# Short matmul groups inside long ones, and later rotation pieces, in a transformer layer on eight cores

### What is the reference?

```python
# x: 16 x 2048 x 1024, 16 heads of 64, FF = 4096
Q, K, V = x @ Wq.T, x @ Wk.T, x @ Wv.T          # split into heads
Q, K = rope(Q), rope(K)
probs = softmax(where(causal, Q @ K.T / 8, -inf))
attn = (probs @ V) @ Wo.T
x = layernorm(x + attn)
h = gelu(x @ binarize(w1).T + b1)               # binarize: mean |w| of a row times sign(w)
x = layernorm(x + h @ binarize(w2).T + b2)
```

### What does the change do?

The plan looks for a long group first. Once four matmuls of an 8-matmul group are out, one short group that is ready is placed whole before the fifth, in the other bank. The bank of a group is now the one not held by the open group, or, with none open, the other one than that of the last such group; semaphore counts follow from per-bank counts. `units` numbers groups in the order in which they end. The Q and K groups are due one step earlier, the sums A six steps later, the rotation pieces at ticks +6, +6, +9 in place of +4, +5, +8. At the start the load of Wv is asked for behind the second block of x, and the first rotation is flushed up to tick 9.

```diff
-            due, rel = first_step(P, b) - 13, (P - 1) * PER
+            due, rel = first_step(P, b) - 14, (P - 1) * PER
...
-        out.append((76 + 64 * q, 72 + 64 * q, ("A", q)))
+        out.append((82 + 64 * q, 78 + 64 * q, ("A", q)))
...
-            at(tick + 4, ("rope_cos", u))
-            at(tick + 5, ("rope_sin", u))
-            at(tick + 8, ("rope", u))
+            at(tick + 6, ("rope_cos", u))
+            at(tick + 6, ("rope_sin", u))
+            at(tick + 9, ("rope", u))
...
-    plan.append(("wv_load", 0, 0))
     for u in (("Q", 0, 0), ("K", 0, 0)):
         whole(u, 0)
     plan.append(("x_load", 0, 1))
+    plan.append(("wv_load", 0, 0))
     whole(("N", 0, 0), 0)
-    flush(8)
+    flush(9)
...
             if open_unit is None:
-                held = False
+                cands, held = [], False
                 for x in order:
                     if ready(*x, n) and not (held and x[2][0] in "QKV"):
-                        open_unit, i_mm = x[2], 0
-                        order.remove(x)
-                        break
+                        cands.append(x)
                     held = held or x[2][0] in "QKV"
-                if open_unit is None:
+                cands = [x for x in cands if unit_mms(x[2]) == 8] or cands
+                if not cands:
                     break
+                open_unit, i_mm, inner = cands[0][2], 0, False
+                order.remove(cands[0])
+            elif i_mm >= 4 and not inner and unit_mms(open_unit) == 8:
+
+                x = next((x for x in order if x[2][0] in "NBTA" and ready(*x, n)), None)
+                if x:
+                    inner = True
+                    made += unit_mms(x[2])
+                    whole(x[2], n)
...
+    bank_of, uses, running, last_bank = {}, [0, 0], [], 1
     for ev in plan:
...
+        if ev[2] == 0:
+            bk = 1 - (bank_of[running[-1]][0] if running else last_bank)
+            last_bank = last_bank if running else bk
+            bank_of[u] = (bk, uses[bk])
+            uses[bk] += 1
+            running.append(u)
+        if ev[2] == unit_mms(u) - 1:
+            running.remove(u)
             units[u] = len(units)
...
-                if i == 0 and n >= 2:
-                    e.wait_ge(SEM["fill_free%d" % (n % 2)], n // 2)
+                if i == 0 and bank_of[u][1] >= 1:
+                    e.wait_ge(SEM["fill_free%d" % bank_of[u][0]], bank_of[u][1])
```

More of the change, by code:

```diff
@@ L203, in make_plan @@
     at(NST - 12, ("x2f_load", 0))
-    open_unit, i_mm = None, 0
+    open_unit, i_mm, inner = None, 0, False
     credit = 0.0
     def emit_fill(n, count):
-        nonlocal open_unit, i_mm
+        nonlocal open_unit, i_mm, inner
         made = 0
@@ L432, in build_program @@
     units, qk_no, v_no, n_no, b_no = {}, {}, {}, {}, {}
+    bank_of, uses, running, last_bank = {}, [0, 0], [], 1
     for ev in plan:
-        if ev[0] == "fill" and ev[2] == 0:
-            u = ev[1]
-            units[u] = len(units)
[L437 to L444, removed]
+        if ev[0] != "fill":
+            continue
+        u = ev[1]
+        if ev[2] == 0:
[6 more added lines that the diff above has]
+            running.remove(u)
+            units[u] = len(units)
+            no = {"Q": qk_no, "K": qk_no, "V": v_no, "N": n_no, "B": b_no}.get(u[0])
+            if no is not None:
+                no[u] = len(no)
     qk_units = sorted(qk_no, key=qk_no.get)
@@ L453, in build_program @@
             last_use[(u[1], u[3] // 4)] = max(last_use.get((u[1], u[3] // 4), 0), units[u] + 1)
-    n_fill = len(units)
     def bank(u):
-        i = units[u] % 2
+        i = bank_of[u][0]
         return psF[:, i * 512:(i + 1) * 512]
@@ L710, in pe_prog @@
                 u, i = ev[1], ev[2]
-                kind, n = u[0], units[u]
+                kind = u[0]
                 ps = bank(u)
                 last = i == unit_mms(u) - 1
-                if i == 0 and n >= 2:
-                    e.wait_ge(SEM["fill_free%d" % (n % 2)], n // 2)
+                if i == 0 and bank_of[u][1] >= 1:
+                    e.wait_ge(SEM["fill_free%d" % bank_of[u][0]], bank_of[u][1])
                 if kind in "QK":
@@ L834, in pe_prog @@
                 elif n == 1:
-                    e.wait_ge(SEM["fill_free0"], (n_fill + 1) // 2)
-                    e.wait_ge(SEM["fill_free1"], n_fill // 2)
+                    e.wait_ge(SEM["fill_free0"], uses[0])
+                    e.wait_ge(SEM["fill_free1"], uses[1])
                 else:
@@ L889, in act_prog @@
                 e.copy(x2t[t % 2][:, hf * 512:(hf + 1) * 512], bank(u)).then_inc(
-                    SEM["fill_free%d" % (units[u] % 2)], 1)
-                e.wait_ge(SEM["fill_free%d" % (units[u] % 2)], units[u] // 2 + 1)
+                    SEM["fill_free%d" % bank_of[u][0]], 1)
+                e.wait_ge(SEM["fill_free%d" % bank_of[u][0]], bank_of[u][1] + 1)
                 e.sem_inc(SEM["t_ev"], 1)
@@ L929, in free @@
         def free(u):
-            return SEM["fill_free%d" % (units[u] % 2)]
+            return SEM["fill_free%d" % bank_of[u][0]]
         for ev in plan:
@@ L990, in dve_prog @@
                                 ALU.mult).then_inc(free(u), 1)
-                e.wait_ge(free(u), units[u] // 2 + 1)
+                e.wait_ge(free(u), bank_of[u][1] + 1)
                 e.tensor_tensor(nsq, prod[:, 0:1], prod[:, 1:2], ALU.max).then_inc(SEM["n_sq"], 1)
```

### What does the profiler show before the change?

How to read it: one execution, slowest core, us unless ns; L and a number is a source line. 1 busy time by engine, 2 the same in 40 slices (tenths; PEclk the granted TensorE clock), 3 DMA queues, 4 the chain that set the end, 5 groups by cost and what they waited for, 6 DMA issues and landing times.

```text
span 2314.9 us, 33463 instructions; the slowest of 8 cores (2284.6 to 2314.9 us)
## 1 busy us (share of the span) xinstructions
PE 1973.3 (85%) x9732; PEld 830.8 (36%) x9732; DVE 946.7 (41%) x1412; ACT 994.0 (43%) x1186; POOL 701.1 (30%) x725
## 2 busy tenths in 40 slices
PE   3877888777798888877876668899999999999998
PEld 1332333232333333332322224344444444444443
DVE  2466456765435554567676423221111212020303
ACT  0365665675565565656666523122213130304040
POOL 2254234534325543467676434200000000000000
PEclk8998898999899999989888889999999999999999
DMA  7243133334315231345445764520211111111101
GB/s 117 71 101 85 57 99 84 94 92 104 80 31 137 71 89 49 83 125 177 136 134 164 233 227 156 195 73 19 73 37 55 37 55 37 55 46 46 46 28 55
DMA packets 104223, 211.48 MB, mean 91 GB/s; under 512 B 15728, under 2 KB 48752, under 8 KB 102384
## 3 DMA queue, kind: packets, MB, share of 16 engines
q1 hardware_dynamic: 97568, 186.27, 24.4%
q0 software_dynamic: 6480, 23.07, 6.1%
HBM read 148.46 MB, written 67.11 MB: 93 GB/s over the span
## 4 chain that ended last, share of the span: by engine, by line
PE 65%; DVE 10%; issue 9%; DMA 7%; ACT 4%; POOL 2%; SPq 2%; DVEq 1%; ACTq 0%; POOLq 0%
PE psS L823 18%; PE psP L846 10%; PE psF L846 10%; PE psP L807 7%; PE psF L721 6%; PE psS L782 4%; PE psF L729 4%; PE psF L757 4%; ACT AR L868 3%; DMA AR<-AR 2%; DVE AR L940 2%; SPq L482 1%; PE psS L791 1%; DMA x_d<-AR 1%; DVE AR L1048 1%
## 5 line engine op out<-in xcount | busy, mean ns | idle before, releaser
L868 ACT ACTIVATE AR<-psS,cols 128x1024 bf16<-128x1024 f32 (+3 forms) x640 | 593.2, 981 | 411.3 <-PE psS L782 222.2
L918 ACT ACTIVATE AR<-psS,b1s,a 128x512 bf16<-128x512 f32 x256 | 199.0, 777 | 673.5 <-PE psS L823 673.5
L823 PE MATMUL psS<-AR 128*128 128x512 bf16 x2048 | 449.9, 380 | 0.0
L721 PE MATMUL psF<-AR 128*128 128x512 bf16 x1024 | 283.7, 412 | 97.8 <-DVEq L942 45.2
L807 PE MATMUL psP<-AR 128*128 128x512 bf16 (+3 forms) x1280 | 318.9, 376 | 18.8 <-DVE AR L1014 17.4
L823 PEld LDWEIGHTS psS<-AR 128*128 128x128 bf16 x2048 | 200.8, 98 | 243.0 <-issue 4.8
L782 PE MATMUL psS<-AR 64*128 64x512 bf16 (+3 forms) x1280 | 203.8, 376 | 66.1 <-ACT AR L868 49.9
L696 POOL TENSOR_SCALAR cols<-cols 128x1 f32<-128x1 f32 x32 | 7.0, 219 | 804.1 <-DVE cols L1115 804.1
L635 POOL TENSOR_TENSOR AR<-AR 128x512 bf16<-128x512 bf16 x128 | 136.1, 1063 | 335.9 <-DVE AR L940 335.8
L1105 DVE TENSOR_TENSOR AR<-psP,AR 128x1024 f32<-128x1024 f32 x16 | 19.6, 1224 | 516.2 <-PE psP L846 516.2
L846 PE MATMUL psP<-AR 128*128 128x512 bf16 x1024 | 224.5, 380 | 0.0
(11 more groups left out here) (71 smaller groups left out, 1678.8 us busy)
## 6 DMA issues: line engine op xcount, KB each, us to landing
AR<-AR SPq DMA_DIRECT2D x512, 32.0 KB, 1.9
AR<-w1p SPq DMA_DIRECT2D x32, 512.0 KB, 4.1
AR<-xs SPq DMA_DIRECT2D x32, 512.0 KB, 4.2
x_d<-AR SPq DMA_DIRECT2D x32, 512.0 KB, 2.9
AR<-w2p SPq DMA_DIRECT2D x32, 512.0 KB, 5.0
AR<-x_d SPq DMA_DIRECT2D x32, 512.0 KB, 4.4
y<-AR SPq DMA_DIRECT2D x32, 512.0 KB, 2.9
AR<-xp POOLq DMA_DIRECT2D x8, 1024.0 KB, 10.6
```

Source lines behind the costliest of these rows:

```text
L721: mm = e.matmul(ps, wqk[P % 2][kind == "K"][:, i * 128:(i + 1) * 128], x_fm[b][:, i * 512:(i + 1) * 512], start=(i == 0), stop=last)
L823: mm = e.matmul(psS[:, (fc % 4) * 512:(fc % 4 + 1) * 512], bw1[fc // 8][:, dc, (fc % 8) * 128:(fc % 8 + 1) * 128], src[:, :, dc, :], start ...
L868: e.activation(pt[n % NPT].rearrange("p (e q) -> p e q", q=512)[:, :, c0:512], psS[:, o:o + 1024].rearrange("p (e q) -> p e q", q=512)[:, ...
L918: e.activation(h_fm[fc], psS[:, (fc % 4) * 512:(fc % 4 + 1) * 512], AF.Gelu, bias=b1s[:, fc:fc + 1], scale=a1[:, fc:fc + 1]).then_inc(SEM[ ...
```

### How long did it take before?

| | us |
|---|---|
| median of 3 runs (2318.29 to 2448.4) | 2323.56 |
| the profiled execution | 2316.5 |
| its span, slowest core | 2314.9 |
| spans of the 8 cores | 2284.6 to 2314.9 |
| PE busy / DVE / ACT / POOL | 1973.3 / 946.7 / 994.0 / 701.1 |

### What did the forecast say?

The first 1400 us were taken as bound by TensorE's order of work and short waits. Savings of 73 + 9 + 15 us less 25 us coming back made 72 us, so 2251 us, range 2195 to 2315.

### Did it help?

The kernel now needs 2.6% less time.

Ratio of the time after to the time before: 0.9743, 95% interval 0.9719 to 0.9767, so the kernel became 2.6% faster. On the 2323.56 us of before that is 59.7 us less, about 2264 us. The timings of after are 2448.76, 2419.14, 2263.1 and 2261.28 us, with two further ones of 2259.22 and 2261.51 us; in the first two one die ran at a lower granted clock (0.86 and 0.88 on its cores), the kernel before had such runs too, and the ratio leaves them out, so that the plain median of the four, 2341.12 us, says little about the change.

A forecast was written before the change was run, and what follows sets the result against it.

The forecast's parts named there:

- faster by over 2%: Whole kernel: the outcome given chance 0.61, against 0.30 for within 2% and 0.09 for slower by over 2%.
- The main mechanism: TensorE, first 1400 us: a short group mid-long-group has four matmuls, about 1 us, either side, against waits of 1.3 to 2 us.
- two thirds of 109 us of bank waits go, 73 us: TensorE, first 1400 us: of 109 us waiting for VectorE to empty psF banks, two thirds go, 73 us.
- the later rotation lets the square go ahead, 9 us: GpSimd: the square passes a rotation piece awaiting its transfer; half of 18.0 us before the norm sums goes, 9 us.
- 17 slow stretches fewer, 15 us: TensorE after a pair of gaps: four matmuls took 1.91 us, not 1.04; some 17 fewer such stretches save 15 us.
- 25 us come back at the exponentials: Steps without enough filling are bound by the exponentials: 49.9 us of waits before, perhaps 25 us more.
- The way to the other side: Attention blocks begin with forced groups, scores wait about 1.5 us in each of 64, banks still wait: 2375 us.

The follow-up runs named there:

- the later ticks alone: Kernel before with sums A at 82, rotation at +6, +6, +9, Wv load behind x's second block, flush up to 9; Q and K still due 13 steps ahead: 0.9933.

### Why was the prediction right or wrong?

The forecast was 2251 us, 72 us below 2323.56, in a range of 2195 to 2315, with faster by over 2% the likeliest. The ratio of 0.9743 stands for 59.7 us, so the direction was right and the gain came out 12 us smaller than forecast. The main mechanism was right; the term of the sum that failed is that of the bank waits, where 73 us were to go and 49 went.

In what follows a bank is one of the two 512-column buffers (psF) that TensorE fills and another engine, mostly VectorE, empties (the eviction). Long groups are the 8-matmul ones of Q, K, V and the output projection (W); short ones are N (2 matmuls, norms of Q and K from their squares), B (1, spreads N's result), T (transposes) and A (sums of |w1|). Waits are TensorE's, summed over the span, as means of the eight cores of one profile. The mean core took 44.0 us less in the profiled pair. "The placing alone" is a kernel with the short groups inside long ones and the new bank rule, and every tick and load as before.

**The main cause, shown.** It is the place of the short group in the middle of a long one: half a long group on either side hides part of the eviction before it and part of its own. The placing and the bank rule alone took the kernel to 0.9793, 48 of the 59.7 us. With the short group after one matmul in place of four it took 0.9979 of the time before, after seven 0.9990: the position carries nine tenths of the placing's effect ((0.9979 - 0.9793) / (1 - 0.9793)). Waits for a bank were 145 us with four, 184 with one, where N and B waited (145.0 us before short groups), and 182 with seven, where the long groups waited (162.3 us). Long groups first and the new bank rule do not bring the gain by themselves, since they were the same in all three.

Against the kernel before, bank waits are only part of what the placing won. In its profile they fell by 15 us, N's wait for its square by 15.6 us, and TensorE's busy time by 12.8 us, since it worked less at the lower clock. N's gain was there with the short group after one and after seven matmuls too (3.3 and 2.8 us left), but there the banks took it back.

**The step "two thirds of 109 us of bank waits go, 73 us": mis-sized.** This is the step that failed. Counted in full, on the mean core, bank waits were 160 us, and 111 after: 49 us went, three tenths and not two thirds. Of its 109 us the forecast had 83 before long groups and 26 before short ones (norm sums and transposes), and let both shrink alike. Before long groups half went (117.8 to 60.1, 58 us). Before short groups the waits rose, from 42.1 to 51.0 us, and in the kernel with the placing alone to 67.4. The forecast had held about 1 us of matmuls on either side for nearly enough cover. In the rows of after the evictions themselves take 0.16 to 0.69 us, but VectorE takes them up in its turn: in one place about 3 us of other work stood before the two short reads that free B's bank, and the next long group waited 2.10 us. Part of the 49 us bought no time, as the steps on the exponentials and on what stays open say.

**The step "the later rotation lets the square go ahead, 9 us": right in size, wrong in cause.** The wait of N for its square fell from 18.0 to 6.4 us. But it fell to 2.4 us with the placing alone, and stayed at 20.9 us with the later ticks alone. So it is the late place of N that gives the square its time. The later rotation alone took 23 us off VectorE's own waits for the transfers that swap halves (37.9 to 14.7 us), which TensorE hardly felt: with the rotation put back early in the kernel after, the mean span was 2256.0 us against 2256.1, and the ratio 0.9775 [0.975, 0.9801] overlaps that of after.

**The step "17 slow stretches fewer, 15 us": right in size.** On the six cores whose matmul records are complete in both traces TensorE's busy time fell from 1965.1 to 1951.5 us for the same 9732 matmuls, 13.6 us. On these cores the time in which it worked at the lower of its two clock levels, 1.2 GHz against 2.4, fell from 184.9 to 151.0 us; half of these 34 us is 17 us. The stretches at the lower level were fewer by ten and not 17 (42.8 to 33.2), and each cost more than the 0.9 us assumed. The rows of after show the two levels: four matmuls took 1.91 us at a granted clock of 0.50, soon after an idle stretch of 5.99 us, and 1.03 us at 1.00 some 20 us further on. The granted clock of the slowest core's first 1400 us rose from 0.90 to 0.92. The Trainium skill, "TensorE: Matmul & The Clock Gate", section "Wait — 56ns, not 53.3ns?", gives 426.7 ns from start to start for 512 columns at the lower level and 215.7 ns at the upper. This case agrees on both: the four slow matmuls started 427 ns apart, and in the MLP 256 took 55.25 us, or 215.8 ns each.

**The step "25 us come back at the exponentials": too small, and one place was overlooked.** Scores waited 18.0 us more for ScalarE, the matmuls of probs times V, which wait mostly for VectorE to empty psP, 6.5 us more (20.5 to 27.0), and B 14.6 us more for the result of N, which was not forecast at all: 39 us in sum. The last of these is absent with the placing alone (4.5 us), small with the later ticks but without the placing (7.8 us), and present in the kernel after with the rotation early (18.9 us). That points to the earlier due date of Q and K, which both of the first lack, but it was not tried by itself.

**Not in the sum:** the sums A. Asking for them six ticks later took away their 8.1 us wait, and alone gave 0.9974. On the mean core the measured terms are then 49 (banks), 12 (square), 14 (clock) and 8 (sums A) less 39, which is 44, as the profiled pair shows.

**The way to the other side** (blocks that begin with forced groups, the scores waiting 1.5 us in each of 64, 2375 us) did not come about: the scores' wait for the rotation was 13.3 us before and 16.1 us after, in two places both times. Its price was not worked out either: 64 times 1.5 us is 96 us, which gives about 2420 us and not 2375.

What stays open: the placing with all other changes of after gave half a per cent more than the placing alone (0.9743 against 0.9793, the intervals apart by only 0.0003). Which tick holds it is not settled beyond the 0.26% of the sums A measured by themselves. In the profiles bank waits fell from 145 to 111 us between these two, yet all waits stayed (293.5 and 295.4 us), and the mean core gained 2.0 us. About half of the half per cent seems to be that the slowest core came closer to the mean one: over the executions behind the ratios it lay 16 us above it with the placing alone (two executions) and 9 us above it in after (four). Why was not tested.

### What carries over to other kernels?

With two banks in turn, a short group between two long ones leaves little work to hide an eviction behind. Put it into the middle of a long group in the other bank, so that both banks have half a long group to be emptied in, and test the position itself: after one matmul and after seven of eight the gain was almost gone (0.9979 and 0.9990 against 0.9793). Expect part of what goes at the banks to come back elsewhere, here at the exponentials. Measure the cover against the time from the end of a group to the release of its bank, with the evicting engine's queue in it, and not against the length of the eviction.

### What did the runs show of the hardware?

Waits alone do not give the time; idle time and the slow matmuls behind it have to be added. With the short group after one matmul the kernel had 7 us more of waits than before (333.0 against 326.1), its busy time on the six complete cores was 4.9 us lower (1960.2 against 1965.1), and its mean span was 1.1 us longer. With all of the change 30.7 us less of waits and 13.6 us less of busy time stand beside 44.0 us less of mean span.

Over the MLP all eight cores ran dense matmuls in the profiled runs before and after, and from 1550 to 2240 us the granted clock was 1.00 on every one of them, with 215.8 ns from one 512-column matmul to the next on the slowest. But for the last few us of the span, the last stretch at the lower level ended at 1477 us before and at 1354 us after: nearly the whole cost of that level lay in the attention part.
